# Moving the last pass's loads to ScalarE's DMA queue and its stores to GpSimd's, in an attention and mixture-of-experts layer on eight cores

## The chip, the cores and the metric

The kernel runs on the 8 cores of one Trainium2 chip. The 16 sequences are split over the cores, two to each, and every core runs the same program on its own data; nothing is exchanged between cores. The metric is the device time in microseconds of the slowest core.

In the rows below PE is TensorE, DVE is VectorE, ACT is ScalarE, POOL is GpSimd and SP is SyncE. A DMA queue is named by the engine whose program starts its transfers. L584 is line 584 of the kernel.

## The reference

The input X has 16 sequences of 4096 rows of 1024 values. One layer is computed, attention and then a mixture of experts, each between two layer norms:

```python
x = x + layernorm(attention(layernorm(x), Wq, bq, Wk, bk, Wv, bv))   # causal, one head of 1024
x = x + layernorm(ffn(layernorm(x), ...))

def ffn(u):
    s = softmax(u @ centroids.T + expert_biases)                     # 16 experts
    g = the two largest entries of s in each row, the others 0
    routed = sum over e of g[e] * (u @ Wr[e].T + br[e])              # Wr: 16 x 1024 x 1024
    shared = (sum over i of u @ Ws[i].T + sum of bs) / 2
    return u + routed + shared
```

## The kernel before

Each core takes its two sequences one after the other, and each sequence in three stages. Stage A normalises X, and forms K and V. Stage B does the attention of 32 tiles of 128 rows, adds the residual and writes the result, x1, to memory (`x1scr`). Stage C is the mixture of experts, and the change lies at its end.

Stage C works on two chunks (`ch`) of 16 tiles (`t`) of 128 rows. All 16 experts are computed for every row, and the gates of those not chosen are 0. A chunk has four parts:

- Its head: for each tile a load of x1 into `x1td` (two buffers) on SP's queue, layer norm (`emit_ln`), transposition into `u2T`, the logits of the router and their exponentials.
- The gates, the shared expert into the accumulator `acc` (16 tiles of 128 x 1024 float32), and expert 0.
- Experts 1 to 15, each over the 16 tiles. `emit_expert_tile` gives PE 16 matmuls (L682) into psA for even tiles and psB for odd ones, and DVE one scaled accumulation into `acc` (L692). The weights of expert e + 2 are loaded into the buffer `wr` on POOL's queue as soon as expert e has read it; the load converts float32 to bfloat16.
- With the last expert, and tile by tile behind its accumulation, `emit_final(t, ch)`: load the tile's x1 again into `x1td` (L558; the transfer itself is started in the helper `dma`, so its rows say L109); on DVE the statistics of `acc` (L563, L565, L567, L570); on ACT the inverse root by Ln and Exp (L573, L576); on DVE the normalisation into `yt` (L580, two buffers) and the addition of x1 (L584); then the store of `yt` to Y. This pass over 16 tiles is called the last pass below. It comes four times: two chunks for each of two sequences.

Three rules of the helper class `Prog` set the order of the work. Each engine carries out its instructions, transfers to be started included, in the order in which the program names them. A buffer's readers and writers are awaited by semaphores, from whichever queue. And a queue has one transfer at a time: a transfer waits until the one before it on the same queue has landed, since `dma` adds the queue's own count to what it waits for:

```python
evs = self._gather(reads, writes, extra) + [(q, self.cnt[q])]
waits = self._prune(eng, evs)
```

At the end of each chunk `flush` closes a block: the engines come together there before the next block's instructions begin, though transfers may still be under way. At the end of a sequence `barrier` has every engine wait for all transfers as well.

Of the kernel before, what the change touches and what calls it, by code (L numbers as in the profile page):

```python
# [168 lines left out]
def build(upto="full", taps=()):  # L169
# [4 lines left out]
    Yd = nc.dram_tensor("Y", [SPC, S, D], F32, kind="ExternalOutput").ap()  # L174
    x1s = nc.dram_tensor("x1scr", [SPC, S, D], F32, kind="Internal").ap()
# [28 lines left out]
    with contextlib.ExitStack() as octx:  # L204
        P = Prog(nc, octx)
# [49 lines left out]
        for seq in range(SPC):  # L255
            with contextlib.ExitStack() as sctx:
# [6 lines left out]
                with contextlib.ExitStack() as actx:  # L263
# [58 lines left out]
                    for t in range(NT):  # L322
                        par = t % 2
# [35 lines left out]
                with contextlib.ExitStack() as bctx:  # L359
# [42 lines left out]
                    for i in range(NT):  # L402
                        par = i % 2
# [106 lines left out]
            with contextlib.ExitStack() as cctx:  # L510
# [7 lines left out]
                x1td = [CE(nc.sbuf_tensor(f"x1td{seq}_{i}", [128, D], F32)) for i in range(2)]  # L518
# [3 lines left out]
                yt = [CE(nc.sbuf_tensor(f"yt{seq}_{i}", [128, D], F32)) for i in range(2)]  # L522
# [32 lines left out]
                def emit_final(t, ch):  # L555
                    par = t % 2
                    gt = ch * CHT + t
                    P.dma("qs", x1td[par][:], x1s[seq, gt * 128:(gt + 1) * 128, :],  # L558
                          writes=[x1_b[par]])
                    st = stC[par]  # L560
                    tt = st["t"]
                    P.op("vector", lambda e, o=tt[:, 0:6], i=acc[:, t * D:t * D + 512]:
                         e.bn_stats(out=o, in_=i), reads=[acc_tb[t]], writes=[st["bn_a"]])  # L563
                    P.op("vector", lambda e, o=tt[:, 6:12], i=acc[:, t * D + 512:t * D + 1024]:
                         e.bn_stats(out=o, in_=i), reads=[acc_tb[t]], writes=[st["bn_b"]])  # L565
                    P.op("vector", lambda e, o=tt[:, 12:14], i=tt[:, 0:12]:
                         e.bn_aggr(out=o, in_=i),  # L567
                         reads=[st["bn_a"], st["bn_b"]], writes=[st["mv"]])
                    P.op("vector", lambda e, o=tt[:, 14:15], i=tt[:, 13:14]:
                         e.tensor_scalar(out=o, in0=i, scalar1=EPS, scalar2=None, op0=ALU.add),  # L570
                         reads=[st["mv"]], writes=[st["ve"]])
                    P.op("scalar", lambda e, o=tt[:, 15:16], i=tt[:, 14:15]:
                         e.activation(out=o, in_=i, func=AF.Ln),  # L573
                         reads=[st["ve"]], writes=[st["lnv"]])
                    P.op("scalar", lambda e, o=tt[:, 16:17], i=tt[:, 15:16]:
                         e.activation(out=o, in_=i, func=AF.Exp, scale=-0.5),  # L576
                         reads=[st["lnv"]], writes=[st["rstd"]])
                    P.op("vector", lambda e, o=yt[par][:], i=acc[:, t * D:(t + 1) * D],
                         m=tt[:, 12:13], r=tt[:, 16:17]:
                         e.tensor_scalar(out=o, in0=i, scalar1=m, scalar2=r,  # L580
                                         op0=ALU.subtract, op1=ALU.mult),
                         reads=[acc_tb[t], st["mv"], st["rstd"]], writes=[yt_b[par]])
                    P.op("vector", lambda e, o=yt[par][:], i=x1td[par][:]:
                         e.tensor_tensor(out=o, in0=o, in1=i, op=ALU.add),  # L584
                         reads=[x1_b[par]], writes=[yt_b[par]])
                    P.dma("qs", Yd[seq, gt * 128:(gt + 1) * 128, :], yt[par][:],
                          reads=[yt_b[par]])

                for ch in range(NCH):
# [4 lines left out]
                    for t in range(CHT):  # L594
                        par = t % 2
                        gt = base + t
# [99 lines left out]
                    for t in range(CHT):  # L696
                        par = t % 2
# [50 lines left out]
                    for e_i in range(1, NE):  # L748
                        sl = e_i % 2
                        for t in range(CHT):  # L750
                            emit_expert_tile(e_i, t)
                            if e_i == NE - 1:
                                emit_final(t, ch)
                        if e_i + 2 < NE:
                            P.dma("qg", wr[sl][:].rearrange("p (c n) -> p c n", n=1024),
                                  WrTd[e_i + 2].rearrange("(c p) n -> p c n", p=128),
                                  writes=[wr_b[sl]])
# [51 lines left out]
```

How the kernel before makes its waits and increments, by code:

```python
        def run(e, waits=waits, emit=emit, sem=sems[sn], sems=sems):  # L84
            for wn, wv in waits:
                e.wait_ge(sems[wn], wv)
            emit(e).then_inc(sem, 1)
# [18 lines left out]
        def run(e, waits=waits, out=out, in_=in_, sem=sems[q], sems=sems):  # L106
            for wn, wv in waits:
                e.wait_ge(sems[wn], wv)
            e.dma_start(out=out, in_=in_).then_inc(sem, 16)
# [16 lines left out]
                def run(e, waits=waits, sems=sems):  # L126
                    for wn, wv in waits:
                        e.wait_ge(sems[wn], wv)
```

## Time and profile before

| | us |
|---|---|
| median of 2 runs | 7288.91 (7286.92 to 7290.9) |
| the profiled execution, its own time | 7284.87 |
| its span on the slowest core, core 7 | 7283.3 |
| span of the fastest core, core 1 | 7257.4 |
| PE busy in that span | 6040.6 |
| DVE busy | 2820.8 |

The profiled execution is one execution taken on the slowest core; its span runs from the first to the last instruction of that core. Busy times are sums over the engine's instructions. The mean granted TensorE clock was 0.923 or 0.924 of full speed on every core. Idle time in brackets behind a row is what the engine stood still just before the row's instruction, with what ended it.

### The profile page before, as it was taken

How to read it: one execution, taken by the hardware profiler on the slowest of the kernel's cores; microseconds unless marked ns; L12 is line 12 of the kernel's file. 1: busy time of each engine (PE TensorE's matmuls, PEld its weight loads, DVE VectorE, ACT ScalarE, POOL GpSimd, SP SyncE). 2: the span in 40 equal slices, each digit the busy share in tenths (PEclk: the TensorE clock that was granted, in tenths of full speed). 3: DMA queues.
4: the chain of work that ended last, by engine and by line, in shares of the span. 5: the costliest groups of instructions: out<-in, count | busy, mean ns of one | idle time of the engine just before them, and what ended most of it. 6: DMA issues, size and time to landing. Idle time of an engine off the chain costs nothing. (4 is left out here: it accounts for less than half of the span.)

```text
span 7283.3 us, 75110 instructions; the slowest of 8 cores (7257.4 to 7283.3 us)
## 1 busy us (share of the span) xinstructions
PE 6040.6 (83%) x29408; PEld 2731.7 (38%) x29408; DVE 2820.8 (39%) x4144; ACT 905.2 (12%) x1496; POOL 69.4 (1%) x88
## 2 busy tenths in 40 slices
PE   1987888489999569999859788875899993799996
PEld 0433333234444224444324333332344441344442
DVE  1224444333333533333432344443333345333335
ACT  0432222200000010000024222222000002000000
POOL 0000000000000000000000000000000000000000
PEclk9988999689999779999979899996999996899998
DMA  5221110302222411222242211103122224022113
GB/s 123 88 72 66 44 44 25 91 12 35 35 47 35 123 40 24 47 35 35 69 119 85 67 65 44 37 34 75 24 35 36 46 47 139 0 39 43 35 35 101
DMA packets 152655, 399.47 MB, mean 55 GB/s; under 512 B 12372, under 2 KB 12756, under 8 KB 152052
## 3 DMA queue, kind: packets, MB, share of 16 engines
q0 software_dynamic: 74256, 144.86, 12.4%
q1 hardware_dynamic: 57028, 205.78, 8.4%
q10 hardware_dynamic: 21024, 44.05, 1.8%
q8 instruction: 237, 3.88, 0.2%
q14 instruction: 110, 0.90, 0.0%
HBM read 453.51 MB, written 85.98 MB: 74 GB/s over the span
## 5 line engine op out<-in xcount | busy, mean ns | idle before, releaser
L682 PE MATMUL psA<-wr,u2T 128*128 128x512 bf16 x8192 | 1888.0, 384 | 79.4 <-DVE acc L692 79.4
L682 PE MATMUL psB<-wr,u2T 128*128 128x512 bf16 x8192 | 1868.4, 381 | 60.4 <-DVE acc L692 60.4
L682 PEld LDWEIGHTS psA<-wr,u2T 128*128 128x128 bf16 x8192 | 807.1, 99 | 1082.2 <-issue 145.9
L682 PEld LDWEIGHTS psB<-wr,u2T 128*128 128x128 bf16 x8192 | 803.7, 98 | 1046.1 <-issue 96.0
L692 DVE SCALAR_TENSOR_TENSOR acc<-psA,g_ch,acc 128x1024 f32<-128x1024 f32 x512 | 657.0, 1283 | 1053.9 <-PE psA L682 1053.9
L692 DVE SCALAR_TENSOR_TENSOR acc<-psB,g_ch,acc 128x1024 f32<-128x1024 f32 x512 | 657.0, 1283 | 1041.5 <-PE psB L682 1041.5
L477 PE MATMUL psA<-V,PT 128*128 128x512 bf16 x2112 | 548.1, 416 | 146.4 <-DVE PT L470 96.9
L573 ACT ACTIVATE stC<-stC 128x1 f32<-128x1 f32 x64 | 13.0, 203 | 4292.6 <-DVE stC L570 4292.6
L412 PE MATMUL psS<-KT,QT 128*128 128x512 bf16 (+3 forms) x2304 | 481.5, 365 | 54.1 <-ACT scores L422 52.3
L477 PEld LDWEIGHTS psA<-V,PT 128*128 128x128 bf16 x2112 | 209.9, 104 | 432.7 <-issue 256.9
L412 PEld LDWEIGHTS psS<-KT,QT 128*128 128x128 bf16 x2304 | 220.5, 99 | 317.0 <-issue 88.3
L306 PE MATMUL psT<-identb_sb,u2t 128*128 128x128 bf16 x512 | 65.0, 307 | 304.4 <-DVE u2t L164 299.1
L292 PE MATMUL psA<-wk,uTA 128*128 128x512 bf16 x1024 | 235.4, 384 | 53.7 <-DMA bkr<-bk 53.7
L292 PE MATMUL psB<-wq_sb,uTt 128*128 128x512 bf16 x1024 | 239.6, 388 | 15.3 <-DMA uTt<-uTscr 15.3
L470 DVE COPY PT<-psT 128x1024 bf16<-128x1024 bf16 (+7 forms) x160 | 95.1, 594 | 364.4 <-PE psT L465 364.3
L292 PE MATMUL psB<-wv,uTA 128*128 128x512 bf16 x1024 | 232.1, 380 | 0.0
L164 DVE TENSOR_SCALAR uA<-xtA,stA 128x1024 bf16<-128x1024 f32 x64 | 52.0, 812 | 430.0 <-ACT stA L161 430.0
L436 DVE TENSOR_REDUCE smB<-scores 128x1 f32<-128x512 f32 (+3 forms) x288 | 176.3, 637 | 88.9 <-ACT scores L422 82.0
L450 ACT ACTIVATE pr<-scores,smB 128x1024 bf16<-128x1024 f32 (+7 forms) x160 | 159.1, 996 | 300.3 <-DVE smB L442 211.4
L454 DVE TENSOR_REDUCE smB<-pr 128x1 f32<-128x1024 bf16 (+7 forms) x160 | 164.2, 1026 | 80.6 <-ACT pr L450 80.6
L306 PE MATMUL psT<-identb_sb,uA 128*128 128x128 bf16 x512 | 40.6, 224 | 155.9 <-DVE uA L164 155.9
L306 PEld LDWEIGHTS psT<-identb_sb,u2t 128*128 128x128 bf16 x512 | 49.5, 138 | 318.0 <-issue 317.7
(116 smaller groups left out, 3342.7 us busy)
## 6 DMA issues: line engine op xcount, KB each, us to landing
wr<-WrT POOLq DMA_DIRECT2D x64, 2048.0 KB, 16.4
x1td<-x1scr SPq DMA_DIRECT2D x128, 512.0 KB
xtA<-X SPq DMA_DIRECT2D x64, 512.0 KB
xtB<-X SPq DMA_DIRECT2D x64, 512.0 KB
x1scr<-att SPq DMA_DIRECT2D x64, 512.0 KB
Y<-yt SPq DMA_DIRECT2D x64, 512.0 KB
uTscr<-uTA ACTq DMA_DIRECT2D x64, 256.0 KB, 4.0
uTt<-uTscr ACTq DMA_DIRECT2D x64, 256.0 KB, 2.6
```

Of the source, the lines that this page charges most:

```text
L164: e.tensor_scalar(out=o, in0=i, scalar1=m, scalar2=r, op0=ALU.subtract, op1=ALU.mult),
L292: e.matmul(ps[:, n * 512:(n + 1) * 512], uTap[:, c * 128:(c + 1) * 128], W[:, c * 1024 + n * 512: c * 1024 + n * 512 + 512], start=(c == 0 ...
L306: last = e.transpose(psd[:, c * 128:(c + 1) * 128], src[:, c * 128:(c + 1) * 128], ident)
L412: last = e.matmul(ps[:, 0:w], qt[:, c * 128:(c + 1) * 128], KT[:, c * S + g * 512: c * S + g * 512 + w], start=(c == 0), stop=(c == DC - 1))
L436: e.reduce_max(out=o, in_=i, axis=AX.X),
L450: e.activation(out=o, in_=i, func=AF.Exp, bias=b, scale=ISC),
L454: e.reduce_sum(out=o, in_=i, axis=AX.X),
L470: e.tensor_copy(out=o, in_=i),
L477: last = e.matmul(psA[:, n * 512:(n + 1) * 512], pt[:, jj * 128:(jj + 1) * 128], Vb[:, j * D + n * 512: j * D + n * 512 + 512], start=(j = ...
L573: e.activation(out=o, in_=i, func=AF.Ln),
L682: last = e.matmul(ps[:, n * 512:(n + 1) * 512], u2T[:, t * 1024 + c * 128: t * 1024 + (c + 1) * 128], wr[sl][:, c * 1024 + n * 512: c * 10 ...
L692: e.scalar_tensor_tensor(out=o, in0=i, scalar=gsc, in1=o, op0=ALU.mult, op1=ALU.add),
```

## The change

In `emit_final` the load of x1 is started on ACT's queue (`qc`) in place of SP's (`qs`), and the store of Y on POOL's (`qg`) in place of SP's. The load at the head of each chunk, one per tile, stays on SP. No computation changes.

```diff
--- before.py
+++ after.py
@@ -555,7 +555,7 @@
                 def emit_final(t, ch):
                     par = t % 2
                     gt = ch * CHT + t
-                    P.dma("qs", x1td[par][:], x1s[seq, gt * 128:(gt + 1) * 128, :],
+                    P.dma("qc", x1td[par][:], x1s[seq, gt * 128:(gt + 1) * 128, :],
                           writes=[x1_b[par]])
                     st = stC[par]
                     tt = st["t"]
@@ -583,7 +583,7 @@
                     P.op("vector", lambda e, o=yt[par][:], i=x1td[par][:]:
                          e.tensor_tensor(out=o, in0=o, in1=i, op=ALU.add),
                          reads=[x1_b[par]], writes=[yt_b[par]])
-                    P.dma("qs", Yd[seq, gt * 128:(gt + 1) * 128, :], yt[par][:],
+                    P.dma("qg", Yd[seq, gt * 128:(gt + 1) * 128, :], yt[par][:],
                           reads=[yt_b[par]])
 
                 for ch in range(NCH):
```

The instructions of PE and DVE keep their order. On ACT, at the end of the first chunk's gates, where the last pass of the first sequence begins (`sdash_ch` are the router's exponentials, `stC` the statistics; the figure after a name is the sequence, the one after the underscore the buffer), stood before:

```order
L640 ACTIVATE sdash_ch0<-rl_ch0,gsm0_1 128x16
L573 ACTIVATE stC0_0<-stC0_0 128x1
L576 ACTIVATE stC0_0<-stC0_0 128x1
L573 ACTIVATE stC0_1<-stC0_1 128x1
L576 ACTIVATE stC0_1<-stC0_1 128x1
L573 ACTIVATE stC0_0<-stC0_0 128x1
```

and stands now:

```order
L640 ACTIVATE sdash_ch0<-rl_ch0,gsm0_1 128x16
L109 DMA x1td0_0<-x1scr 128x1024
L573 ACTIVATE stC0_0<-stC0_0 128x1
L576 ACTIVATE stC0_0<-stC0_0 128x1
L109 DMA x1td0_1<-x1scr 128x1024
L573 ACTIVATE stC0_1<-stC0_1 128x1
L576 ACTIVATE stC0_1<-stC0_1 128x1
L109 DMA x1td0_0<-x1scr 128x1024
```

In front of each pair of Ln and Exp there is now the start of the load of that tile.

On SP, at the end of the first sequence's first chunk (the two branches close its block and open the next), stood before:

```order
L109 DMA x1td0_0<-x1scr 128x1024
L109 DMA Y<-yt0_0 128x1024
L109 DMA x1td0_1<-x1scr 128x1024
L109 DMA Y<-yt0_1 128x1024
L136 UNCONDITIONAL_BRANCH
L138 UNCONDITIONAL_BRANCH
L109 DMA x1td0_0<-x1scr 128x1024
L109 DMA x1td0_1<-x1scr 128x1024
```

and stands now (the loads ahead of the branches are those of the chunk's own head):

```order
L109 DMA x1td0_0<-x1scr 128x1024
L109 DMA x1td0_1<-x1scr 128x1024
L136 UNCONDITIONAL_BRANCH
L138 UNCONDITIONAL_BRANCH
L109 DMA x1td0_0<-x1scr 128x1024
L109 DMA x1td0_1<-x1scr 128x1024
```

The loads and stores of the whole pass have gone from this queue, and the next chunk's first load follows on the head's.

On POOL, at the same seam, stood before:

```order
L109 DMA wr0_0<-WrT 128x8x1024
L109 DMA wr0_1<-WrT 128x8x1024
L136 UNCONDITIONAL_BRANCH
L138 UNCONDITIONAL_BRANCH
L109 DMA wr0_0<-WrT 128x8x1024
L109 DMA wr0_1<-WrT 128x8x1024
```

and stands now, at the end of the pass:

```order
L109 DMA Y<-yt0_1 128x1024
L109 DMA Y<-yt0_0 128x1024
L109 DMA Y<-yt0_1 128x1024
L136 UNCONDITIONAL_BRANCH
L138 UNCONDITIONAL_BRANCH
L109 DMA wr0_0<-WrT 128x8x1024
L109 DMA wr0_1<-WrT 128x8x1024
```

The 16 stores of the pass now stand between the last two weight loads of one chunk and the first two of the next.

## Rows read from the trace of the kernel before

**Rows 1.** The head of the page: span, instructions, and busy time of each engine.

```profile
span 7283.3 us, 75110 instructions; the slowest of 8 cores (7257.4 to 7283.3 us)
PE 6040.6 (83%) x29408; PEld 2731.7 (38%) x29408; DVE 2820.8 (39%) x4144; ACT 905.2 (12%) x1496; POOL 69.4 (1%) x88
```

**Rows 2.** The chain of waits, last pass: shares; then start us, length us, what.

```profile
by line: DMA x1td<-x1scr 35.2%; DMA Y<-yt 27.9%; DVE yt L584 13.7%; PE psA L682 7.2%; PE psB L682 5.8%; issue 3.4%; DVE acc L692 0.9%; DVE yt L580 0.6%; DVEq L86 0.5%; SPq L108 0.5%; DVE stC L563 0.5%; DVE stC L565 0.4%; DVE stC L567 0.2%; 
...
7180.60 2.65 DMA Y<-yt
...
7183.32 3.51 DMA x1td<-x1scr
...
7187.00 1.24 DVE yt L584
```

**Rows 3.** Timeline, last pass: start us, us, engine, line, operation, count, [idle before].

```profile
7163.19 0.81 DVE L580 TENSOR_SCALAR yt<-acc,stC 128x1024 f32<-128x1024 f32 x1 [0.70 <-ACT stC L576]
7164.10 1.23 DVE L584 TENSOR_TENSOR yt<-yt,x1td 128x1024 f32<-128x1024 f32 x1
...
7172.91 1.28 DVE L692 SCALAR_TENSOR_TENSOR acc<-psA,g_ch,acc 128x1024 f32<-128x1024 f32 x1
...
7174.33 6.33 PE L682 MATMUL psA<-wr,u2T 128*128 128x512 bf16 x16 [4.05 <-DVE acc L692]
...
7175.57 0.15 PEld L682 LDWEIGHTS psA<-wr,u2T 128*128 128x128 bf16 x1 [0.28 <-issue]
...
7176.54 0.20 ACT L576 ACTIVATE stC<-stC 128x1 f32<-128x1 f32 x1
...
7176.85 0.81 DVE L580 TENSOR_SCALAR yt<-acc,stC 128x1024 f32<-128x1024 f32 x1 [0.70 <-ACT stC L576]
...
7179.24 1.23 DVE L584 TENSOR_TENSOR yt<-yt,x1td 128x1024 f32<-128x1024 f32 x1 [1.58 <-DMA x1td<-x1scr]
...
7180.39 1.28 DVE L692 SCALAR_TENSOR_TENSOR acc<-psB,g_ch,acc 128x1024 f32<-128x1024 f32 x1
...
7181.81 3.61 PE L682 MATMUL psB<-wr,u2T 128*128 128x512 bf16 x16 [1.15 <-DVE acc L692]
```

**Rows 4.** The waits by engine: us in total, times, longest us.

```profile
DVE yt L584 <- DMA x1td<-x1scr: 97.6, 60, 2.0
```

**Rows 5.** DMA issues with median us to landing; then POOL's queue by time.

```profile
wr<-WrT POOLq DMA_DIRECT2D x64, 2048.0 KB, 16.4
...
Wsh<-wshscr ACTq DMA_DIRECT2D x2, 2048.0 KB, 9.5
...
CTs<-CT POOLq DMA_DIRECT2D x2, 32.0 KB, 10.8
...
1342.84 0.48 POOL L109 DMA_DIRECT2D bs1r<-bs  x1 [1.98 <-DMA bs0r<-bs]
```

**Rows 6.** One pass (third of four) as a window.

```profile
core 7: us, PE busy (x) PEld busy (x) DVE busy (x) ACT busy (x) POOL busy (x), PEclk, DMA share, GB/s
5971.00:6094.00 123.00, 71.15 (x257) 27.20 (x254) 79.47 (x113) 6.49 (x32) 0.00 (x0) 0.82 0.35 128
```

**Rows 7.** Timeline at the first seam between two chunks.

```profile
2509.03 0.34 SPq L109 DMA_DIRECT2D Y<-yt  x1
2510.30 0.87 POOL L109 DMA_DIRECT2D wr<-WrT  x1 [177.18 <-POOLq L136]
2511.76 0.32 SPq L109 DMA_DIRECT2D x1td<-x1scr  x1
...
2522.47 0.69 DVE L148 BATCH_NORM_STATS2 stC<-x1td 128x6 f32<-128x512 f32 x1 [13.57 <-DMA x1td<-x1scr]
...
2530.73 0.69 DVE L148 BATCH_NORM_STATS2 stC<-x1td 128x6 f32<-128x512 f32 x1 [3.61 <-DMA x1td<-x1scr]
...
2602.73 0.69 DVE L148 BATCH_NORM_STATS2 stC<-x1td 128x6 f32<-128x512 f32 x1 [0.25 <-DMA x1td<-x1scr]
```

**Rows 8.** Timeline, the last row of the span.

```profile
7280.15 0.34 SPq L109 DMA_DIRECT2D Y<-yt  x1
```

## The prediction

> **What bounds the kernel now.** I started with the head of the page [rows 1]: PE is busy 83% of the span, DVE 39%, so by shares this is a TensorE kernel. The change, however, touches only the last expert's pass over the 16 tiles of a chunk, four passes of about 125 us each, and what it is worth has to be read there. The chain of waits of the last pass [rows 2] is not made of matmuls: it goes round store of Y, load of x1td, add (L584), store of Y, once per tile, 2.7 + 3.5 + 1.2 us and a few hundredths between them. The same rows show why: the load of the next tile starts at 7183.32, 2.7 us after the store at 7180.60, just when that has landed, since one queue takes one transfer at a time. In the order of instructions by time [rows 3] the add on DVE then sits idle for the load, 1.58 us in the tile shown, and behind the add, on DVE, stand the accumulation (L692) that frees the PSUM buffer and with it the matmuls of the tile after next: PE waits 4.05 us for DVE acc. The waits table [rows 4] gives the total: L584 was held by the load 60 times, 97.6 us, that is 15 times in each pass; the first tile of a pass finds its load landed.
>
> **The change, term 1: the wait at L584.** The loads go to ACT's queue, the stores to POOL's. Nothing is added in number: 64 loads and 64 stores are issued as before. A DVE instruction that waits for nothing still starts about 0.10 us after its predecessor ends (normalise L580 ends at 7164.00 in the first tile, the add starts at 7164.10 [rows 3]). So the removable part is 97.6 − 60 × 0.10 = 91.6 us. The same from one tile: accumulation to accumulation takes 7180.39 − 7172.91 = 7.48 us, its idle 1.58 − 0.10 = 1.48 goes, 6.00 us remain. Those 6.00 are DVE with its two short trips to ACT, in one dependent row: 3.94 from L692 to L580, 0.91 on to the add, 1.15 on to the next L692.
>
> Does anything else come due before 6.00 us? Taking A as the start of the accumulation of tile t−1:
> - The load of tile t stands on ACT behind the Exp of tile t−1, which ends at A + 3.8 [rows 3]. Its own waits are long over by then: the previous load was issued 6 us earlier, and the add of tile t−2, the last reader of that buffer, ends as A begins. It has to be there at A + 6.00 + 4.85 = A + 10.9. That leaves 7.1 us for a transfer that takes 3.5 [rows 2]. What is queued behind it on ACT are Ln and Exp of tile t (L573, L576), needed at A + 9.3; they are not held, as the load waits for nothing. The trace shows ACT's queue with a load of 2048 KB in 9.5 us, 2.4 per 512 KB [rows 5], so one of 512 KB there should take no longer than on SP.
> - The store of t−1 is issued at A + 6.2, while the load of t is ending. Even if both shared the DMA engines so badly that they took their sum, 2.7 + 3.5 = 6.2, the load would land before A + 10.9.
> - The stores run one after the other on POOL's queue, so each has 6.0 us, and yt is rewritten two tiles later. The trace has no 512 KB transfer from POOL. The nearest rows: 2 KB took 0.5 to issue and 2.0 more to land (bs0r, for which bs1r waited 1.98), and wr, which reads eight times the bytes (1024 x 1024 float32), landed in 16.4, or 2.0 per 512 KB [rows 5]. The far row is CTs, 10.8 us for 32 KB that lie in very small pieces. I take 3.2, next to the rows with long rows of data; ends 2.5 and 10.8.
> - PE's rows show 3.6 us for a tile at the upper of its two levels (2.4 GHz) and 6.3 for one mostly at the lower (1.2 GHz) [rows 3]; over the pass the granted clock is 0.82 and PE is busy 71 of 123 us [rows 6], some 4.4 per tile. With two PSUM buffers a slow tile has until the second accumulation after the one that freed it, so single slow tiles are covered.
>
> So term 1 is −91.6 us in full.
>
> At this point the Trainium skill has two rules against the change. "DMA: Bandwidth & Descriptors", section "Issuing engines are not separate DMA queues", says that transfers started by different engines run on the same 16 DMA engines, and that spreading them saves only the issue time. The rows show another cost than the one it weighs: SP held the load back until the store had landed [rows 2], and the loads were not slowed by sharing. By the rule alone the sum would be near zero. "SBUF — State Buffer", section "A bandwidth-pool intuition that's wrong (but worth ruling out)", has a POOL-issued transfer of 620 ns take 3100 ns beside a two-port DVE copy, as its descriptors can't be written meanwhile. No row here shows a POOL store beside DVE work. By that figure a store would take 2.5 us more, 5.7 instead of 3.2, still under the 6.0.
>
> **Term 2: the two seams between chunks of one sequence.** Now SP issues the last store at 2509.03; x1td waits until it has landed, 2511.76, while POOL has already sent for wr at 2510.30. The first load then takes 10.7 us (2511.76 to the first statistics at 2522.47) where 3.5 is usual, and the next starts its statistics 8.3 us later [rows 7]. After the change SP is free: x1td goes out at about 2510.5, and wr stands on POOL behind the last store, which lands at about 2512.3. The first tile could start by 2514, 8 us sooner. But both weight loads still have to come in, 2 us later than now, and all later loads of the chunk's head run beside them. The bounds: +8 at a seam if all is kept; −7.3 (10.7 − 3.4) if one more load than now falls under a weight load. I take 3 us of gain each, nearer to zero than to 8, since the same bytes share the same stretch: −6 us. wr is needed only after the chunk's head, whose sixteenth tile comes 93 us later, at 2602.73.
>
> **Term 3: where a store's landing is waited for.** At the end of each sequence a barrier waits for the last store (now 3.1 us from issue at 7280.15 to the span's end [rows 8]). There the store is 2.7 now and 3.2 plus some issue time then; I take +0.7 each, +1.4 us, ends 0 and, by the CTs row, 8 each. By the Trainium skill, "DMA: Bandwidth & Descriptors", section "Latency and other measured facts", the first byte comes after about 1 us from POOL against 0.6 from SP, which would make this term 0.8.
>
> **Sum.** −91.6 − 6 + 1.4 = −96.2. Against the profiled execution's own 7284.9: 7188.7. That execution stands 4.0 us under the median of 7288.9; on the median's footing the changed kernel takes 7192.7, say 7192 us, 1.3% less. A measurement of this kernel can tell about 2% from no change, so this counts as "same".
>
> **The rivals.**
> - PE takes over. If the shorter gaps left its clock at the lower level throughout, a tile would cost 16 × 0.43 = 6.9 us (a weight load of 0.15 after 0.28 idle there, 0.43 from one to the next [rows 3]), 0.85 more than 6.00, 60 times: +51, 7243 us. For it: 0.82 granted and whole tiles at 6.3. Against: in the rows a tile of 6.33 is followed by one of 3.61, and the gaps only get shorter. 5%.
> - The stores on POOL set the pace. They decide from 6.0 us each, and make it slower than before from 7.5 (6.0 + 97.6/60 less 0.1). At the price of CTs, 10.8 and some 0.5 of issue, a tile would take 11.3: 3.8 × 60 = +228 on the present, about 7517 us. For it: no row shows such a store, and the rule on descriptors above. Against: wr at 2.0 per 512 KB. 2%.
> - The seams turn into a loss, 7.3 at each instead of 3 gained: 7213 us. For it: 10.7 us for a load beside wr. 6%.
> - The split brings nothing because the transfers share the engines (the first rule above, as a mechanism: load and store overlapping take what they took in a row). Then a load has 7.1 us for 6.2, so even this gives no wait; for the present time, 7289, a load would have to take 8.6, the 7.1 and the 1.5 that is waited now. 2%.
>
> **How the numbers follow.** The forecast has 84%, the rivals 5, 2, 6 and 2%, and 1% is left for a gain over 2% that I see no source for. The low end: all of term 1, 8 at each seam, no tail, gives 7284.9 − 107.6 + 4 = 7181, and 5 less for the spread of repeats (7286.9 to 7290.9 now): 7176. The high end takes in the seams' loss: 7213. Faster by over 2%: 0.01; slower by over 2%: 0.02 (stores at POOL's worst); within 2%: 0.97.
>
> **What would show it.** In the profile after: no idle of L584 for x1td beyond a tenth of a microsecond; 6.0 us from L692 to L692 in the last pass; the pass as a whole some 23 us shorter; the chain of waits through it made of DVE and the two ACT steps; the first load of the second chunk out before wr. Wrong would be L584 or L580 waiting for a DMA, DVE acc waiting for PE at 6.9 us per tile, Ln or Exp late on ACT, or a chunk's head longer than now.

## The result, and the profile after

| | before | after |
|---|---|---|
| the executions compared, us | 7286.9, 7290.9 | 7214.3 to 7221.0 |
| ratio to before, 95% interval | | 0.9903 (0.9882 to 0.9924) |
| the ratio times 7288.9 | | 7218 |
| span of the profiled execution, slowest core | 7283.3 | 7217.5 |
| mean span of the 8 cores | 7272.7 | 7203.9 |

The kernel became 1% faster, less than the 2% that can be told from no change by the bound given with the prediction. 71 us were gained; the forecast was 97, and 7218 lies 5 us above the range of 7176 to 7213. Executions in which the cores of one die ran at a lower clock are left out, except where a single stage is read from cores that kept their clock in it.

The head of the page after, and its two lines on the moved transfers (queue, count, size, median us from issue to landing), answer to [rows 1] and [rows 5]:

```profile
span 7217.5 us, 75180 instructions; the slowest of 8 cores (7187.9 to 7217.5 us)
...
PE 6029.8 (84%) x29408; PEld 2730.2 (38%) x29408; DVE 2820.7 (39%) x4144; ACT 904.3 (13%) x1496; POOL 103.9 (1%) x152
...
x1td<-x1scr ACTq DMA_DIRECT2D x64, 512.0 KB, 3.3
Y<-yt POOLq DMA_DIRECT2D x64, 512.0 KB, 2.9
```

POOL has 64 instructions more, the stores. A store from POOL lands 2.9 us after its issue, a load on ACT after 3.3. The waits table (us, times, longest) has no row any more in which L584 waits for a transfer. What L580 and L584 wait for is now, but for rows of 1.5 us (twice, L580 behind a store) and 0.5 us (once, L584 behind L580),

```profile
DVE yt L580 <- ACT stC L576: 48.7, 62, 1.1
```

This row was 44.7 us, 64 times, in the trace before. The timeline of the last pass, core 1, one tile of it, answers to [rows 3]:

```profile
7125.04 1.28 DVE L692 SCALAR_TENSOR_TENSOR acc<-psA,g_ch,acc 128x1024 f32<-128x1024 f32 x1
...
7125.78 0.55 POOL L109 DMA_DIRECT2D Y<-yt  x1 [5.48 <-DVE yt L584]
...
7126.47 5.30 PE L682 MATMUL psA<-wr,u2T 128*128 128x512 bf16 x16 [2.45 <-DVE acc L692]
...
7128.67 0.20 ACT L576 ACTIVATE stC<-stC 128x1 f32<-128x1 f32 x1
7128.74 0.33 ACTq L109 DMA_DIRECT2D x1td<-x1scr  x1
...
7129.05 0.81 DVE L580 TENSOR_SCALAR yt<-acc,stC 128x1024 f32<-128x1024 f32 x1 [0.77 <-ACT stC L576]
...
7129.97 1.22 DVE L584 TENSOR_TENSOR yt<-yt,x1td 128x1024 f32<-128x1024 f32 x1
...
7131.11 1.28 DVE L692 SCALAR_TENSOR_TENSOR acc<-psB,g_ch,acc 128x1024 f32<-128x1024 f32 x1
```

The load for the next tile goes out behind ACT's Exp, the add has no idle in front of it, and from one accumulation to the next it is 6.07 us. PE still waits for the accumulation, 2.45 us where it was 4.05. The chain of waits between 7125 and 7135 says the same in shares:

```profile
by line: issue 31.3%; DVE acc L692 25.8%; DVE stC L563 13.9%; DVE stC L565 12.1%; DVE yt L580 8.2%; DVE stC L567 4.4%; ACT stC L573 4.2%; ACT stC L576 4.2%; DVE stC L570 3.3%; DVEq L86 2.1%; ACTq L86 0.7%; DVE yt L584 0.6%
```

Against [rows 2], DMA is gone from it; what is left is DVE in one dependent row, the two ACT steps, and the starts of instructions ("issue"; L584 is small here because the chain runs on through the accumulation that starts beside its end).

**Where the time went.** To see what else moved I cut both spans at the starts of fixed instructions (the first and last L584 of each pass, the first load of `wk`, the load of `CTs`) on all 8 cores. Means of 8 cores, us:

| stretch | before | after | difference |
|---|---|---|---|
| the four passes, first to last L584 | 454.6 | 365.8 | −88.8 |
| the two stretches from one pass to the next | 1070.7, 1069.2 | 1069.8, 1070.3 | −0.9, +1.2 |
| last add of sequence 0 to the load of `wk` | 5.0 | 7.2 | +2.1 |
| last add to the span's end | 4.5 | 7.0 | +2.5 |
| sequence 1, stages A and B (`wk` to `CTs`) | 1207.0 | 1220.6 | +13.6 |
| sequence 1, `CTs` to its first pass | 1068.7 | 1070.7 | +2.1 |
| sequence 0 up to its first pass | 2393.0 | 2392.5 | −0.6 |

The sum is −69, as the mean spans have it (differences are taken before rounding). The largest entry besides the passes is one that the prediction did not have: 13.6 us in code that the change does not touch. A window over stage B of sequence 1, from its first to its last L493, core 7 before and core 1 after (columns as in [rows 6]):

```profile
4066.11:4899.40 833.29, 674.66 (x3504) 313.67 (x3501) 377.00 (x696) 214.65 (x314) 0.00 (x0) 0.94 0.14 48
```

```profile
4026.78:4873.87 847.09, 688.70 (x3504) 317.32 (x3501) 376.96 (x696) 214.72 (x314) 0.00 (x0) 0.93 0.14 47
```

13.8 us longer, with the same 3504 matmuls, and DVE and ACT busy to within 0.1 us as long; PE is busy 14.0 us longer, and the granted clock is 0.93 for 0.94. So the time is in matmuls that ran at the lower of the clock's two levels (1.2 and 2.4 GHz). The trace's record of the granted clock says it directly: of this stage 95.6 us were at the lower level before, on all 8 cores, and 126.3 after, on seven of the 8 (122.9 on core 7). At half the speed, 31 us more are worth at most 15. The tenth tile shows one such place. Timeline before, core 7:

```profile
4223.56 1.11 ACT L493 ACTIVATE att<-psA,smB 128x1024 f32<-128x1024 f32 x1 [10.05 <-PE psA L477]
...
4227.86 1.46 PE L412 MATMUL psS<-KT,QT 128*128 128x384 bf16 x8 [1.05 <-ACT scores L422]
...
4237.01 3.61 PE L477 MATMUL psA<-V,PT 128*128 128x512 bf16 x16 [1.09 <-DVE PT L470]
```

and after, core 1:

```profile
4184.51 1.11 ACT L493 ACTIVATE att<-psA,smB 128x1024 f32<-128x1024 f32 x1 [10.34 <-PE psA L477]
...
4188.80 1.46 PE L412 MATMUL psS<-KT,QT 128*128 128x384 bf16 x8 [1.33 <-ACT scores L422]
...
4197.96 5.30 PE L477 MATMUL psA<-V,PT 128*128 128x512 bf16 x16 [1.09 <-DVE PT L470]
```

ACT's L493 starts 0.28 us later than it could (idle 10.34 for 10.05), PE waits 0.28 longer at L412, and 9 us on, behind the same 1.09 us of idle, sixteen matmuls take 5.30 us for 3.61.

### The profile page after: what moved, and what is told of

The parts are those of the page before. It is cut to its first block and busy times, and to the rows that moved or that the text cites. A ratio compares the mean times of both kernels' runs of the same rounds, so it can differ in the third digit from the quotient of the medians.

```text
span 7217.5 us, 75180 instructions; the slowest of 8 cores (7187.9 to 7217.5 us)
## 1 busy us (share of the span) xinstructions
PE 6029.8 (84%) x29408; PEld 2730.2 (38%) x29408; DVE 2820.7 (39%) x4144; ACT 904.3 (13%) x1496; POOL 103.9 (1%) x152
## 5 line engine op out<-in xcount | busy, mean ns | idle before, releaser
L692 DVE SCALAR_TENSOR_TENSOR acc<-psA,g_ch,acc 128x1024 f32<-128x1024 f32 x512 | 657.0, 1283 | 1053.7 <-PE psA L682 1053.7
L692 DVE SCALAR_TENSOR_TENSOR acc<-psB,g_ch,acc 128x1024 f32<-128x1024 f32 x512 | 656.9, 1283 | 1041.9 <-PE psB L682 1041.9
L412 PE MATMUL psS<-KT,QT 128*128 128x512 bf16 (+3 forms) x2304 | 479.4, 364 | 54.1 <-ACT scores L422 52.2
L412 PEld LDWEIGHTS psS<-KT,QT 128*128 128x128 bf16 x2304 | 220.0, 99 | 315.5 <-issue 85.9
L653 PE MATMUL psA<-Wsh,u2T 128*128 128x512 bf16 x512 | 153.5, 467 | 15.5 <-DVE gT_ch L740 15.5
```

What stands on the lines that cost most here:

```text
L412: last = e.matmul(ps[:, 0:w], qt[:, c * 128:(c + 1) * 128], KT[:, c * S + g * 512: c * S + g * 512 + w], start=(c == 0), stop=(c == DC - 1))
L653: e.matmul(ps[:, n * 512:(n + 1) * 512], u2T[:, t * 1024 + c * 128: t * 1024 + (c + 1) * 128], Wsh[:, c * 1024 + n * 512: c * 1024 + n * 5 ...
L692: e.scalar_tensor_tensor(out=o, in0=i, scalar=gsc, in1=o, op0=ALU.mult, op1=ALU.add),
```

## The experiments

Four theories of the extra 14 us stand behind the runs, and the expectations call them by letters: T1, the clock differs by chance from one execution to the next, or with other start times; T2, the queues cost it; later T3, the place of instructions in ACT's program does it; and T2', something that the moved transfers leave behind does it.

**b_again and a_again: both kernels once more**, with no edit.

> The kernel before once more, for the time from the first weight load of the second sequence's stage A (wk) to the first load of its stage C (CTs), 1204 to 1209 us on the eight cores in the first profile, while in the changed kernel's profile it was 1217 to 1224. Nothing of the change lies there. Theory T1 (clock): the excess of 13.6 us is TensorE's granted clock, which falls in other tiles of stage B from one execution to the next or with other start times; then this stretch should move by several us here too, on some cores at least, and the last passes stay at 112 to 117 us. Theory T2 (the queues cost it): the kernel before gives 1204 to 1209 on all eight cores every time.

> The changed kernel once more. T1: wk to CTs of the second sequence anywhere between 1204 and 1224, not the two values 1217 and 1224 again on all cores. T2: 1217 to 1224 again. Both: last passes of 91.1 to 91.7 us from first to last store, ratio to the kernel before 0.988 to 0.992.

Ratios 1.0006 (0.9971 to 1.0041) and 0.9889 (0.9841 to 0.9937). The passes took 455.3 and 365.8 us. Stage B of sequence 1 was 833.3 on six cores and 836.6 on two of the kernel before, and 847.0 (846.6 to 847.3) on all eight of the changed one. Chance from one execution to the next does not explain 13.6 us in this stretch of these two kernels. It does move other stretches: stage B of sequence 0, the same instructions, was near 843.9 on all cores of both kernels in the first traces, and near 837.2 on some cores of both in the repeats. With the repeat's ratio, the changed kernel comes to 7208 us, inside the forecast's range, so the miss by 5 us is within the spread of repeats, while the 13 us in stage B are in both.

**e1_load_only: only the load moved; e2_store_only: only the store moved.** Against the changed kernel, in this order:

```diff
-P.dma("qg", Yd[seq, gt * 128:(gt + 1) * 128, :], yt[par][:],
+P.dma("qs", Yd[seq, gt * 128:(gt + 1) * 128, :], yt[par][:],
```

```diff
-P.dma("qc", x1td[par][:], x1s[seq, gt * 128:(gt + 1) * 128, :],
+P.dma("qs", x1td[par][:], x1s[seq, gt * 128:(gt + 1) * 128, :],
```

> Only the load moves to ACT's queue, the store stays on SP's. The loop of store and load is broken by this alone: last passes about 91 us from first to last store. The seam stays as before (the first load of the chunk's head waits for the last store on SP, wr goes out first). If the stores on POOL cost something elsewhere (T2 with POOL), this is faster than the changed kernel, about 7200; if only the clock decides (T1), it is within some 15 us of it.

> Only the store moves to POOL's queue, the load stays on SP's. The loop is broken by this alone too: last passes about 91 us, no idle of the add for x1td. T2 with POOL: wk to CTs of the second sequence 1217 to 1224 as in the changed kernel; T1: anywhere between 1204 and 1224. Time within 10 us of the changed kernel's.

| | passes | last add to `wk` | last add to end | stage B, sequence 1 | mean span | ratio |
|---|---|---|---|---|---|---|
| before | 454.6 | 5.0 | 4.5 | 833.3 | 7272.7 | 1 |
| before, repeat | 455.3 | 5.0 | 4.5 | 833.3, 836.6 | 7275.9 | 1.0006 |
| both moved | 365.8 | 7.2 | 6.5 to 7.9 | 847.0 | 7203.9 | 0.9903 |
| both moved, repeat | 365.8 | 7.2 | 6.5 to 7.5 | 847.0 | 7194.3 | 0.9889 |
| load only | 366.1 | 5.1 | 4.5 to 4.7 | 843.6 | 7188.1 | 0.9890 (0.9841 to 0.9938) |
| store only | 364.3 | 7.0 | 6.5 to 6.6 | 832.8 to 843.6 | 7184.4 | 0.9878 (0.9829 to 0.9928) |

The ratios of both moved, load only and store only can't be told apart. The two stretches behind a last add can.

Either half gives the whole gain of the passes: the wait went because load and store no longer stand on one queue, not because of where they stand. In the timeline of the run with the store alone moved (core 4), the load goes out on SP at 7133.70, as soon as the add before it has read the buffer, and the store on POOL behind it, so that the two overlap:

```profile
7133.53 1.28 DVE L692 SCALAR_TENSOR_TENSOR acc<-psA,g_ch,acc 128x1024 f32<-128x1024 f32 x1
7133.70 6.45 SPq L109 DMA_DIRECT2D x1td<-x1scr  x2
7134.85 0.54 POOL L109 DMA_DIRECT2D Y<-yt  x1 [5.85 <-DVE acc L692]
...
7139.66 1.28 DVE L692 SCALAR_TENSOR_TENSOR acc<-psB,g_ch,acc 128x1024 f32<-128x1024 f32 x1
```

In this tile the store is 1.15 us behind the load, since the store before it, the longest of the 64 with 5.8 us, had only just landed; in the next tiles it is 0.5 us. The store lands after 4.7 us (median of this core, 4.4 to 4.7 on the others) instead of 2.9, still under the usual period of 6.07 (6.13 in the tile shown). The 2 us at each of the two places where a store's landing is waited for come with the store on POOL and leave with it. Stage B of sequence 1 is longer with the load alone moved (+10 on all cores), and with the store alone on seven of eight cores (836.5 to 843.6; one had 832.8); neither queue explains it by itself. In this last run the cores of one execution differ by 10.8 us, so the length is not always set by the program alone.

**e3_before_pad2 and e4_after_pad2: tiny copies on ACT.** The code of stage B is the same in both kernels, and on ACT what differs is how many instructions it has carried out before it: the 32 loads of sequence 0 and the waits in front of them. So ACT got two copies of 128x1 per tile of sequence 0's last passes, 64 in all, which write a spare column that nothing reads; in the kernel before and in the changed one.

```diff
+if seq == 0:
+    for _ in range(2):
+        P.op("scalar", lambda e, o=tt[:, 17:18], i=tt[:, 16:17]:
+             e.copy(out=o, in_=i),
+             reads=[st["rstd"]], writes=[pad_b[par]])
```

> The kernel before, with two tiny ScalarE copies (128 x 1, 0.2 us, into an unused column of the statistics) behind the Exp of each tile in the last passes of the first sequence only: 64 more instructions in ACT's program ahead of the second sequence, where ACT idles anyway. Measured is stage B of the second sequence, from its first L493 to its last, so far 833.3 us in 14 of 16 cores of the kernel before (836.6 in two), 847 in all 16 of the changed kernel, 843.6 in 8 of 8 with the load alone moved, 832.8 to 843.6 with the store alone moved. Theory T3 (position): the added DMA instructions shift ACT's program, so that its start hiccups of 0.3 us fall at other places of stage B, and the clock grants other tiles the lower level; then 64 instructions without any DMA shift it too, and stage B takes another multiple of about 3.4 us more, 837 to 850, on nearly all cores alike. Theory T2' (the moved transfers themselves leave something behind): it stays 833.3. The last passes stay 112 to 117 us in both.

> The changed kernel with the same 64 tiny ScalarE instructions in the first sequence. T3: stage B of the second sequence leaves 847.0, to some other step between 830 and 850, the same on nearly all cores. T2': it stays 847. The last passes stay at 91 to 92 us: the copies stand behind the Exp and nothing waits for them (at most 0.2 us per tile if the next load or Ln were late, which it is not, with 5.6 us of idle on ACT).

The first has no time that can be compared, but in its trace six cores kept their clock through stage B of sequence 1 (99 to 102 us at the lower level, where the kernel before has 96 to 102). On these it took 836.3 to 836.8 us, 3.3 more than the kernel before mostly takes. Core 1:

```profile
4404.21:5240.98 836.77, 676.98 (x3504) 314.25 (x3501) 377.00 (x696) 214.67 (x315) 0.00 (x0) 0.94 0.14 47
```

The second has stage B at 847.0 on the four cores that kept their clock, as without copies. So 64 copies move the stage in one kernel and not in the other.

**e7_before_pad35, e8_before_pad16, e9_after_pad29: other numbers of copies.** With other ranges in the edit above there are 35, 16 and 29 copies. If only the place counted, and repeated every 64 instructions, 35 copies would do to the kernel before what the 32 loads and the rest did, and 29 more would take the changed kernel to the place of the kernel before. The count behind this was not exact: in the traces a copy comes with a wait of its own. Ahead of stage B of sequence 1, waits included, ACT has 2275 records before, 2342 after, 2345 with 35 copies, 2400 with 29, 2403 with 64 in the kernel before, and 2275 with the store alone moved. No run puts ACT at exactly the place of another kernel, except the store alone, which leaves it where it was.

> The kernel before with 35 tiny ScalarE copies in the first sequence's last passes: as many instructions as the change adds to ACT's program ahead of the second sequence (32 transfers and 3 further waits), but no transfer moved. T3 (position in ACT's program): ACT starts the copy of the attention result (L493) of the tenth tile of stage B 0.28 us late, as it does in the changed kernel (gap to the matmuls' end 0.49 instead of 0.21), and from there stage B of the second sequence runs 843 to 847 us instead of 833.3, on all undisturbed cores. T2': 833.3 and no late L493 there. Last passes 112 to 117 us in both.

> The same with 16 copies, one per tile of the first chunk. T3: ACT's late starts move to other instructions again, and the length of stage B of the second sequence goes with where they fall: some step of 3.4 us between 833 and 850, alike on the undisturbed cores; no late L493 in the tenth tile. T2': 833.3.

> The changed kernel with 29 tiny ScalarE copies in the first sequence, so that its ACT program stands 64 instructions further than that of the kernel before. 64 more instructions had left stage B at 847.0 (the run with two copies per tile), so T3 with a pattern that repeats every 64 expects the pattern of the kernel before: no late L493 in the tenth tile, stage B of the second sequence near 833 to 837, and the whole 10 to 14 us faster than the changed kernel, about 7195 to 7205. If the pattern doesn't repeat in 64, any other step. T2': 847.

The windows over stage B of sequence 1, core 0, of the kernel before with 35 copies:

```profile
4045.92:4882.70 836.78, 670.64 (x3437) 314.73 (x3502) 377.04 (x696) 214.51 (x314) 0.00 (x0) 0.94 0.13 47
```

and of the changed kernel with 29:

```profile
4018.14:4858.13 839.99, 674.23 (x3437) 315.56 (x3501) 377.30 (x696) 214.76 (x315) 0.00 (x0) 0.93 0.13 47
```

(67 matmul records of core 0 are missing from these traces, so PE's busy time is not to be compared with the windows above; the lengths are.) The first is 3.5 us longer than the kernel before mostly is, on all eight cores (836.8), where 843 to 847 was expected; two of the sixteen cores of the kernel before had this length too. Its ratio is 1.0006 (0.9986 to 1.0026). The second is 7 us shorter than without, 840.0 on seven cores and 843.4 on one, where 833 to 837 was expected; 847.0 had stood on all sixteen cores of the changed kernel's two traces. With 16 copies the eight cores had 839.6 to 846.9, where one length on all was expected. So the sizes were missed, and the rule of 64 does not hold: by it, 64 copies in the kernel before would have left 833.3. What the runs do show is that this stage changes with copies that compute nothing and move no transfer, down by 7 us in the changed kernel and, less surely, up by 3.4 in the kernel before. What the transfers left behind can't be the cause of that part. ACT's place can't be the whole cause either, since the store alone lengthened the stage on seven cores with ACT's program unchanged. The late L493 in the tenth tile was there in the changed kernel, in its repeat, with the load alone moved and with 64 copies in the changed kernel, and not before, with 64 copies there, with the store alone, with 35 or with 29 copies; the runs with 35 and 29 have late starts in other tiles.

**e5_defer and e6_defer_spstore: the next bound, taken on.** After the change DVE still stands idle 0.77 us per tile in front of L580, for ACT's Ln and Exp. In these two, `emit_final` ends behind the Exp, and the rest (L580, L584 and the store) is carried out for tile t − 1 behind the statistics of tile t. In e6 the store is on SP besides.

```diff
                 emit_final(t, ch)
+                if t > 0:
+                    emit_final_b(t - 1, ch)
+        if e_i == NE - 1:
+            emit_final_b(CHT - 1, ch)
```

> The changed kernel with the second half of emit_final (L580, L584 and the store) put one tile later, behind the statistics of the next tile. If the pass is now bounded by DVE's dependent row with the trip to ACT in it (my step on the 6.00 us), the 0.77 us that L580 waits for the Exp goes: about 5.3 to 5.4 us per tile instead of 6.07, the pass 80 to 82 us instead of 91.2 from first to last add, 4 x 10 = 40 us less in all, apart from the steps of 3.4 us in stage B. Rival: PE or the stores on POOL bound it from 6 us on, then no gain.

> As the run before, but with the store left on SP's queue and only the load on ACT's. Passes as there (80 to 82 us). If the 2.0 us more from the last add to the next sequence's weight load and the 2 to 3.4 us more at the end of the span are the price of the stores on POOL, both go: 5.0 and 4.5 us as before, against 7.0 and 6.5.

> The version with the load on ACT's queue, the store on SP's and the second half of emit_final one tile later, once more, for its ratio: the passes save 4 x 34 us against the kernel before (79 to 80 instead of 113.6 from first to last add), the rest is as before up to the steps in stage B of +3 to +10 us, so 7145 to 7175, ratio 0.981 to 0.986.

e5 took 7179.2 us. e6 took 7172.3, and when repeated 7154.1 and 7158.0, with a ratio of 0.9831 (0.9788 to 0.9873), so faster, though whether by 2% stays open; its mean spans are 7149.3 and 7150.5 us. A pass took 77 us from first to last add, where 79 to 82 were expected. Timeline of the repeat, core 1 (L586 is the normalisation, L590 the add, L698 the accumulation here):

```profile
7075.32 1.28 DVE L698 SCALAR_TENSOR_TENSOR acc<-psA,g_ch,acc 128x1024 f32<-128x1024 f32 x1
7075.48 0.35 ACTq L109 DMA_DIRECT2D x1td<-x1scr  x1
...
7078.41 0.15 DVE L570 TENSOR_SCALAR stC<-stC 128x1 f32<-128x1 f32 x1
7078.52 0.81 DVE L586 TENSOR_SCALAR yt<-acc,stC 128x1024 f32<-128x1024 f32 x1
...
7079.43 1.23 DVE L590 TENSOR_TENSOR yt<-yt,x1td 128x1024 f32<-128x1024 f32 x1
7080.57 1.28 DVE L698 SCALAR_TENSOR_TENSOR acc<-psB,g_ch,acc 128x1024 f32<-128x1024 f32 x1
```

DVE has next to no idle left, it is 5.25 us from one accumulation to the next (5.33 in most tiles), and the four passes take 309.6 us for 365.8. Part of that is only moved, since the first add of a pass now comes 2.6 us later. From the first statistics (L563) of a pass to its last add, the four passes take 334.1 us for 379.8 (means of 8 cores), so the split itself gained 46 us, where 40 were expected. This is the fastest version, 122 us of mean span under the kernel before and 53 under the changed one (44 under its repeat). In the 53 there are also 6 us of stage B, which is 841.2 for 847.0, and 3 for the store back on SP. From the last add to the span's end it is 5 us again. The step to the next sequence took 6.4 where 5.0 was expected; I did not follow that.

## Why the prediction was right or wrong

The mechanism of the gain was right, and its size nearly; the sum failed by what it left out or priced too well. Against the forecast on the means of 8 cores:

| term | forecast | measured |
|---|---|---|
| 1, the wait at L584 | −91.6 | −88.8 |
| 2, the seams | −6 | +0.3 |
| 3, landings that are waited for | +1.4 | +4.6 |
| clock in sequence 1, stages A and B | 0 | +13.6 |
| the rest | 0 | +1.5 |

**Term 1** held: no wait of L584 for a load, 6.07 us for a tile where 6.00 was worked out, a pass 22.2 us shorter where 23 was given, no add held back by a load. In the mean of 8 cores the idle in front of L584 fell from 100.8 to 7.0 us; the 97.6 of the prediction were core 7's. Against that, the idle in front of L580 grew from 44.7 to 50.3, which the prediction did not have: it is mostly 0.77 for the 0.70 of [rows 3], and a few tiles have 1.05. The 0.07 lies between the end of Exp and the start of L580 (0.18 us for 0.11; Ln and Exp are as long as before). It is 0.77 with either half of the change alone too, so it comes from neither queue, and I can't say from what. The store from POOL was priced at 3.2 and landed in 2.9.

The two rules of the Trainium skill that were weighed come out so. "DMA: Bandwidth & Descriptors", section "Issuing engines are not separate DMA queues": sharing shows where load and store overlap, in the 4.7 for 2.9 us of the store-only run, and there the trace agrees. What bound this kernel was the program's own rule of one transfer per queue, and giving that up was worth 88.8 us. "SBUF — State Buffer", section "A bandwidth-pool intuition that's wrong (but worth ruling out)": the fivefold time did not show here: DVE is busy 73.5 of 92 us of a pass (window below), and a store still lands in 2.9 us. But the section speaks of a DVE copy, and no copy runs in the pass; in the tile shown, POOL issues the store while the accumulation L692 runs. So the runs don't test that rule.

**Term 2** failed at "I take 3 us of gain each". The timeline after the first seam, core 1, beside [rows 7]:

```profile
2488.29 1.23 DVE L584 TENSOR_TENSOR yt<-yt,x1td 128x1024 f32<-128x1024 f32 x1
2490.14 0.53 POOL L109 DMA_DIRECT2D Y<-yt  x1 [5.53 <-DVE yt L584]
2494.23 21.41 SPq L109 DMA_DIRECT2D x1td<-x1scr  x4
2494.68 0.90 POOL L109 DMA_DIRECT2D wr<-WrT  x1 [4.02 <-POOLq L136]
2498.92 0.69 DVE L148 BATCH_NORM_STATS2 stC<-x1td 128x6 f32<-128x512 f32 x1 [9.40 <-DMA x1td<-x1scr]
```

The load is out before `wr`, as forecast, and lands in 4.7 us for 10.7. But it goes out 4.7 us after the add's end, not 1.6: the block closes on POOL too, and POOL's first instruction of the next block starts only 4.0 us behind the end of the store's issue. Over all cores and both seams, from the last add's start to the first statistics took 12.7 us before and 10.1 after, so 2.6 were gained there; to the statistics of the sixteenth tile it was 89.5 before and 89.6 after. The head gave it all back while its loads and the two weight loads came in. That fits what the prediction had as the reason for choosing near zero ("the same bytes share the same stretch"); no run tests it. The rival that had this turn into a loss of 7.3 did not come either.

**Term 3** failed at "+0.7 each". On POOL the last store is issued 0.63 us after the add's end:

```profile
7209.63 1.22 DVE L584 TENSOR_TENSOR yt<-yt,x1td 128x1024 f32<-128x1024 f32 x1
7211.48 0.53 POOL L109 DMA_DIRECT2D Y<-yt  x1 [5.53 <-DVE yt L584]
```

and the span ends 6.0 us behind its issue, where that was 3.1 [rows 8]. Over the 8 cores it is 4.6 to 6.0: the store lands after 2.9 to 4.3 us, and the span ends 1.7 us behind that. The two places cost 2.1 and 2.5 us, within the ends of 0 and 8.

**What failed most is a step that was never written as one**: that the code outside the passes keeps its time. 13.6 of the 27.4 us between the forecast and the mean spans are there, against 6.3 in term 2, 3.2 in term 3, 2.8 in term 1 and 1.5 in the rest. The instructions of stage B are the same and in the same order; the granted clock is not. The rival "PE takes over" had the clock's danger in the pass itself, where it did not come: the window of the third pass has 0.86 for the 0.82 of [rows 6].

```profile
5958.00:6050.00 92.00, 55.98 (x213) 21.64 (x211) 73.51 (x106) 6.08 (x30) 8.03 (x15) 0.86 0.48 169
```

Shown is that the extra time is TensorE at its lower level (126 us for 96), that in these two kernels it came back in the repeat, and that part of it moves with copies that compute nothing. Only read from rows, not shown, is that a late start of one ACT instruction turns the clock of matmuls 9 us on; with the store alone that late start is missing, and stage B is still longer on seven cores. The cause stays open, and so does how large the step will be in a given kernel: the forecasts for 35 and for 29 copies both missed their size. In the first two traces stages A of both kernels and stage B of sequence 0 hardly differ.

The range failed with it. Its high end was built from the seams' loss alone and had nothing for the clock, although PE is busy 83% of the span and 1% of this one stage is worth 8 us.

## What to carry to other kernels

Where a queue holds back a transfer until the one before it has landed, a load behind a store is a serial chain; putting either one on another queue takes it away, and the one whose landing nobody waits for at a barrier is the one to move: here the load alone gave all that both gave, without the 4.6 us that the store on POOL cost at the two ends. Then read the next idle in the same pass: splitting the finish of a tile over two tiles was worth another 46 us. And where TensorE bounds the rest of the kernel, give any change a margin for the clock in untouched stages (here −0.5 to +14 us in 833), since edits elsewhere, even instructions that do nothing, can move it.

## What the runs showed of the hardware that was not expected

- A stage of 833 us without any change in its instructions took mostly 833.3, 836.8, 840.0, 843.6 or 847.0 us, in kernels that differ only in what ran ahead of it. In most kernels nearly all of the 8 cores agree; with the store alone moved they range from 832.8 to 843.6. The longer it took, the longer TensorE was at its lower level (96 us at 833.3, 126 at 847.0).
- A store of 512 KB started by POOL lands about as soon as one started by SP (2.9 us beside 2.7 [rows 2]), but its issue begins 0.63 us after the instruction that releases it, for 0.13 on SP, and a wait for it at the end of the program takes 2.5 us longer in all.
- Of two transfers of 512 KB that overlap, the store took 4.7 us where it took 2.9 alone (store on POOL, load on SP), and the load 4.8 where it took 3.3 (load on ACT, store on SP, the run `e6_again`). Sharing costs, but less than the 6.2 us of running one after the other [rows 2].
